# Where the up products of a slot stand among the slot's other TensorE work

### What is the reference?

```python
x = x + ffn0(conv(x, cond))                  # gelu feed-forward, 2048 wide
c = mix(x, cond)                             # a 32x32 mixing matrix for each sample ("mixing products")
x = x + oct_down(silu(oct_gate(c)) * oct_up(c))   # layer 1, 1360 wide, ternary weights ("gate", "up")
c = mix(x, cond)
x = x + c @ base_W.T + base_b + lora(c)      # layer 2, with a router over experts
c = mix(x, cond)
q, s = dynamic_quant(c)                      # layer 3, the quantised layer: round(c / s), s from the row's maximum
g = silu((q @ Wg.T) * s * sg) * ((q @ Wu.T) * s * su)
qi, si = dynamic_quant(g)
x = x + (qi @ Wd.T) * si * sd
```

### Which lines change?

The up products are issued directly behind the gate products of the same slot. The transposes of the quantised values, those of the quantised inner values and the layer 1 mixing products follow both. No instruction is added or left out, and the order on the other engines stays.

```diff
@@ -1801,6 +1801,8 @@
                     pe.wait_ge(s_cl, MIX[1, GT * UNITS[u][0] + GT - 1] + 1)
                     wait(pe, s_silu, m)
                     hidden(hid_bank[0], h.gate, u, f).then_inc(s_gate, 1)
+                    wait(pe, s_h32, m)
+                    hidden(hid_bank[1], h.up, u, f).then_inc(s_up, 1)
                 for _, w in due(slot, "turn"):
                     turn(w)
                 for _, w in due(slot, "last"):
@@ -1808,9 +1810,6 @@
                 for at, layer, w in MIXES:
                     if at == slot and layer == 1:
                         mixed(MIX[layer, w], layer, w, SECOND + slot)
-                if f is not None:
-                    wait(pe, s_h32, m)
-                    hidden(hid_bank[1], h.up, u, f).then_inc(s_up, 1)
                 for v, w in due(slot, "down1"):
                     down1(v, w)
                 for at, layer, w in MIXES:
```

### Where does the old version spend its time?

One profiled execution on the slowest core, in us unless ns is written; L12 is line 12 of the kernel. 1 busy time (PEld: TensorE's weight loads), 2 busy tenths in 40 slices (PEclk: granted clock), 3 DMA queues, 4 the chain that ended last, 5 costly groups with the idle time before them and its releaser, 6 DMA issues.

```text
span 1615.7 us, 25665 instructions
## 1 busy us (share of the span) xinstructions
PE 1520.5 (94%) x10472; PEld 805.5 (50%) x10472; DVE 657.2 (41%) x1365; ACT 529.4 (33%) x906; POOL 733.3 (45%) x662
## 2 busy tenths in 40 slices
PE   3899999999999999999999999999999999999884
PEld 3445444545545454454444455555545545555641
DVE  3432222243221442421122335556464656555655
ACT  1323211131221111111133336455463546454633
POOL 1432324324333333433434456666665656664653
PEclk9999989999999999999999999999999999999986
DMA  9331212304041131306140001010101100000000
GB/s 247 101 106 62 80 40 78 80 28 116 14 120 28 59 80 32 103 14 166 60 106 3 17 1 24 16 49 23 41 24 40 32 31 25 16 22 16 14 14 33
DMA packets 107659, 87.34 MB, mean 54 GB/s; under 512 B 51072, under 2 KB 83440, under 8 KB 107543
## 3 DMA queue, kind: packets, MB, share of 16 engines
q1 hardware_dynamic: 100631, 82.74, 18.2%
q10 hardware_dynamic: 6912, 2.96, 0.7%
HBM read 57.34 MB, written 26.94 MB: 52 GB/s over the span
## 4 chain that ended last, share of the span: by engine, by line
PE 81%; DVE 6%; ACT 5%; DMA 3%; POOL 2%; issue 1%; SPq 1%; POOLq 0%; ACTq 0%; DVEq 0%
PE hidden_bank L1676 14%; PE outs_bank L1687 10%; PE outs_bank L1493 8%; PE outs_bank L1494 8%; PE outs_bank L1495 8%; PE hidden_bank L1493 7%; PE hidden_bank L1494 6%; PE hidden_bank L1495 6%; PE aux_bank L1527 4%; PE outs_bank L1772 2%; PE aux_bank L1493 1%; PE aux_bank L1495 1%; PE aux_bank L1494 1%; DMA x_shifted<-x_padded_low 1%; DMA x_padded_low<-x_low 1%
## 5 line engine op out<-in xcount | busy, mean ns | idle before, releaser
L1054 POOL TENSOR_TENSOR hidden_low<-hidden,hidden_high 128x512 f16<-128x512 f32 x128 | 156.1, 1220 | 490.0 <-DVE hidden_high L1468 490.0
L931 ACT ACTIVATE hidden<-hidden_bank,b 128x512 f32<-128x512 f32 x128 | 88.0, 687 | 584.1 <-PE hidden_bank L1495 583.2
L1493 PE MATMUL hidden_bank<-condT_high,w_high 128*128 128x512 f16 x512 | 198.6, 388 | 7.3 <-ACT hidden L931 3.9
L1494 PE MATMUL hidden_bank<-condT_low,w_high 128*128 128x512 f16 x512 | 198.4, 388 | 0.0
L1468 DVE CAST hidden_high<-hidden 128x512 f16<-128x512 f32 x128 | 58.7, 459 | 343.3 <-ACT hidden L931 343.1
L1495 PE MATMUL hidden_bank<-condT_high,w_low 128*128 128x512 f16 x512 | 198.2, 387 | 0.0
L1493 PE MATMUL outs_bank<-w_high,hidden_high 128*128 128x512 f16 x512 | 194.7, 380 | 0.0
L1494 PE MATMUL outs_bank<-w_low,hidden_high 128*128 128x512 f16 x512 | 194.2, 379 | 0.0
L1495 PE MATMUL outs_bank<-w_high,hidden_low 128*128 128x512 f16 x512 | 194.0, 379 | 0.0
L1018 POOL TENSOR_TENSOR hidden_low<-hidden,hidden_high 128x512 f16<-128x512 f32 (+3 forms) x99 | 104.0, 1051 | 180.8 <-ACT hidden_high L883 180.8
L1676 PE MATMUL hidden_bank<-condT_high,oct_gate 128*128 128x512 f16 (+3 forms) x396 | 137.1, 355 | 8.1 <-ACT b_rows L870 7.1
(11 more groups left out here) (279 smaller groups left out, 2682.7 us busy)
## 6 DMA issues: line engine op xcount, KB each, us to landing
x_between<-x SPq DMA_DIRECT2D x8, 1024.0 KB, 4.3
x<-x_between SPq DMA_DIRECT2D x8, 1024.0 KB, 5.4
out<-x SPq DMA_DIRECT2D x32, 256.0 KB, 2.0
x<-in_x SPq DMA_DIRECT2D x7, 1024.0 KB, 5.4
row_bias<-cond_bias SPq DMA_DIRECT2D x22, 256.0 KB, 3.9
x_shifted<-x_padded_high SPq DMA_DIRECT2D x32, 130.0 KB, 2.5
x_shifted<-x_padded_low SPq DMA_DIRECT2D x32, 130.0 KB, 3.0
x_shifted<-x_padded_high SPq DMA_DIRECT2D x32, 129.8 KB, 2.9
```

What stands on the lines that cost most here:

```text
L931: nc.scalar.activation(h32[:, f % 2, :], hid_bank[f % 2][:, :], ACT.Gelu_apprx_tanh, bias=h.b1[:, f:f + 1], scale=1.0 / WS).then_inc(s_act ...
L1054: nc.gpsimd.tensor_tensor(hid[1][:, f % 3, :], h32[:, f % 2, :], hid[0][:, f % 3, :], ALU.subtract).then_inc(s_hl0, 1)
L1493: nc.tensor.matmul(out_ap, left[0], right[0], start=start and k == 0, stop=False)
L1494: nc.tensor.matmul(out_ap, left[0], right[1], start=False, stop=False)
```

### What were the times without the change?

| what | before |
|---|---|
| time, median of 3 runs (lowest, highest) | 1615.39 us (1609.72, 1619.47) |
| time of the profiled execution | 1617.83 us |
| its span | 1615.7 us |
| mean granted clock of TensorE in it | 0.976 |
| TensorE busy (share of the span) | 1520.5 us (94%) |
| VectorE, ScalarE, GpSimd busy | 657.2, 529.4, 733.3 us |
| TensorE's share of the chain that ended last | 81% |

### What was expected?

The prediction took TensorE as the bound of the slot loop: 1615.4 us before, plus 17 us of new waits, minus 6 us of transposes' waits and 2 us of later waits, gave about 1624 us, range 1613 to 1633 us.

### What happened to the run time?

The edit cost 1.2% of the run time.

The kernel with the change takes 1637.24 us (median; 1630.94 to 1638.42) against 1615.37 us before. The medians lie 21.9 us apart; the ratio is 1.0117 with a 95% interval of 1.0094 to 1.014, by which it became slower by about 19 us. The profiled execution of the change took 1630.94 us (span 1628.9 us, mean granted clock 0.979), which is its fastest; the one of before took 1617.83 us (span 1615.7 us, clock 0.976). So the two spans differ by less than the medians.

The account below looks back on a forecast made before the run.

Parts of the forecast that it names:

- slower as the likelier side: Whole kernel: chance 0.53 of slower by over 0.5%, 0.41 of within 0.5%, 0.06 of faster by over 0.5%.
- TensorE bounds the loop, so only its standing counts.: Slot loop: TensorE, busy 158.19 of 160 us, is the bound; time changes only where its own order makes it stand.
- The quantised products wait for the read transposes, about 0.95 us in each of 17 slots, and a little in five more: 17 us.: Slots with chunk and transpose: VectorE's read loses its cover; 17 times 0.95 and 5 times 0.25, about 17 us added.
- The up products, standing in front of the transposes, hide the transposes' waits for the values that ScalarE rounds: 6 us back.: Transposes in the loop: 1.7 us of up products ahead cover waits of 5.4 and 3.2 us; 6 us taken off.
- Later waits shorten for another 2 us.: TensorE after the new idle time: it reaches later waits later, so they shrink; 2 us taken off.
- VectorE and ScalarE may gain slack from the earlier up products, enough for about 1614 us.: Strongest not-slower case, loop: all 8.6 us of transposes' waits go, slack removes as much again; about 1614 us.

### Why was the prediction wrong?

The forecast was 1624 us with a range of 1613 to 1633 us, and slower as the likelier side; the kernel took 1637.24 us against 1615.37. The direction was right, the size too small by more than half.

The main cause of the slowdown: the up products were the cover for VectorE's read of the transposes, and the transposes and mixing products were the cover for VectorE's hidden product, its product of the up sums with silu of the gate sums. That reads the one PSUM bank into which the next slot's up products are written, so these wait for it. The change took both covers away. TensorE now waits 13.7 us for the read transposes (1.1 before) and 13.8 us for the hidden product of the slot before (none before); 12.2 us of other waits went.

- *TensorE bounds the loop, so only its standing counts.* Right. In a stretch of 160 us it was busy for 158.19 us before and for 155.46 us after, at full clock both times.
- *The quantised products wait for the read transposes, about 0.95 us in each of 17 slots, and a little in five more: 17 us.* Right in kind and nearly in size. The trace after has just 17 such waits in slots with a chunk, 0.73 us each as recorded, and none in the five slots with mixing products between; with two that were there before, the total rose by 12.6 us. With the change made only in slots that have transposes and no mixing products, a full unit took 1.67 us more for two waits of 0.75 us, while its gate products waited 0.16 us less: 0.92 us for each.
- *The up products, standing in front of the transposes, hide the transposes' waits for the values that ScalarE rounds: 6 us back.* These waits did go, by 10.2 us. But this is the step that failed. It took the up products for work that is ready whenever TensorE comes to it, because they had never waited. They had never waited because the transposes, with their waits, and the mixing products stood in front of them. In a unit's ninth slot the same late VectorE work stood behind both waits: before the change the transposes waited 0.73 and 0.37 us in that slot, and after it the up products wait 1.92 us instead. No term of the sum held this; it measured 13.8 us, of which four waits of 1.92 us are 7.7.
- *Later waits shorten for another 2 us.* Right: the gate products' waits for ScalarE fell from 7.1 to 5.1 us.
- *VectorE and ScalarE may gain slack from the earlier up products, enough for about 1614 us.* Worked out, 17 us of new waits against twice 8.6 us come to about 1615 us; and the slack did not come. VectorE got later: in the seventh slot the mixing sums now come to it only behind the up products, and its hidden product starts 0.6 us later against the slot's gate products. With the mixing products alone moved behind, the transposes of the ninth slot waited 1.23 us where they had waited 0.73, and the kernel took 1621.67 us, 1.0029 of the 1618.51 us of the kernel before beside it.

That the up products wait because of VectorE's order, and not for TensorE's sake, was shown by changing the other engines alone. With the hidden product moved ahead of the quantised layer's inner values on VectorE, and its copy ahead of their rounding on ScalarE, TensorE's order as in the change, the up products waited for nothing and the kernel took 1624.87 us, a ratio of 1.0050 (to 1616.79 us of the kernel before beside it) where the change has 1.0117. Moved on VectorE alone, the up products waited for nothing either, but the copy stood behind a rounding that had become late, the down products waited 1.97 us per unit, and behind that wait TensorE's granted clock fell (0.83 over 10 us); the kernel took 1645.65 us, a ratio of 1.0174.

The two parts add up. A full unit takes 90.9 us before and 93.64 us after. With the change only in the slots that have transposes and no mixing products it takes 92.57 us, with the change everywhere but there 91.98 us: 1.67 and 1.08 of the 2.74 us.

What stays open: of the 0.74 us that a unit loses by the mixing products alone, the wait that grew shows 0.50; the rest was not attributed. The altered orders of VectorE and ScalarE were not tried on the kernel before, so part of what they gave back may be a gain of their own. A second PSUM bank for the up products, so that they need not wait for the hidden product, was not tried.

### What carries over to other kernels?

Work that never waits need not be ready: look up when everything it needs is finished, the bank that it writes included, and set that against the new place, for what stands in front of it may have been hiding the lateness. A block that moves in one engine's order takes its cover from what followed it and loses the cover of what stood ahead, so both sides need a price. And when another engine's order is changed to fit, every engine in the chain that takes the results in a fixed order has to follow, or the wait only moves.

### What did the runs show of the hardware?

A wait costs more than its idle time in the trace. Two waits recorded as 0.75 us lengthened a unit by 0.92 us each. Matmuls of 512 columns are recorded as 0.38 us long while the next starts 0.215 us after, so the last one's record covers the first 0.17 us of standing. The Trainium skill says in "Perfetto Trace Analysis", section Tensor Engine Instruction, that the end of a matmul in the profile is an estimate and not an observation; these rows agree.

In the kernel with VectorE's order alone altered, ScalarE did not start a copy whose operand had been ready since 1141.33 us (1140.59 + 0.74, VectorE's hidden product) until two roundings (at 1142.86 and 1143.40 us) and another copy (at 1143.72 us), which stand ahead of it in its order, had run: it started at 1144.23 us. The Trainium skill, "PSUM — Partial Sum Buffer", section Engine vs sequencer instructions, calls the queues of ScalarE, VectorE and GpSimd strict FIFO; the row agrees.

In the same kernel the granted clock fell to its lower level, 1.2 GHz, at the down products: TensorE had waited 0.69 us at the transposes before them and 1.97 us directly ahead of them, and the 10 us stretch has a mean of 0.83. With the change, a wait of 1.92 us at the up products left the stretches of 10 us around it at 1.00.

The time of one and the same kernel roughly followed its mean granted clock: the kernel before took 1611.24 us at 0.981 and 1622.04 us at 0.974. At 0.979 it took 1613.26 to 1616.51 us and the change 1630.94 us, at 0.974 1620.07 to 1622.04 us and the change 1636.52 and 1637.96 us: about 14 to 18 us more at either, a little under the 19 us of the ratio. A single pair of profiles (13 us apart here) can hide or add some microseconds in this way.
